# Throwaway products in TensorE's waits between attention and expert 0, an earlier output store, and copies shared with VectorE

## The diff under test

Batches of products of 128x128 by 128x512 on data that is there anyway, whose results nobody reads, are put at eight places of TensorE's program. The store of tile 6's output rows gets a function of its own, which waits for the sum alone and is issued ahead of the transpose of tile 6's halves. Tile 6's halves are cut ahead of the first weight cut, the low one by VectorE instead of GpSimd. Of tile 7's two transposed halves VectorE copies the second. VectorE's work on the masks is reordered. The slot weights go to bank 3 alone, and the wait for them stands ahead of the second half of the up products.

```diff
@@ -279,7 +279,8 @@
         gathered = [[sem(f"gathered{c}{t}") for t in range(DK)] for c in range(2)]
         selT_in = [sem(f"selT_in{c}") for c in range(2)]
         ident_ready = sem("ident_ready")
-        att_turned, attT_out, x1_turned, x1T_out = (sem(n) for n in ("att_turned", "attT_out", "x1_turned", "x1T_out"))
+        att_turned, attT_out, x1_turned = (sem(n) for n in ("att_turned", "attT_out", "x1_turned"))
+        x1T_out = [sem(f"x1T_out{l}") for l in range(2)]
         weights_made, weights_full, weights_ready = (sem(n) for n in ("weights_made", "weights_full", "weights_ready"))
         rows_turned, rows_out = ([sem(f"{n}{l}") for l in range(2)] for n in ("rows_turned", "rows_out"))
         gate_full, up_full, tanh_ready = sem("gate_full"), sem("up_full"), sem("tanh_ready")
@@ -390,6 +391,10 @@
                 sp.wait_ge(x1_cut, j + 1)
                 passed()
                 sp.dma_start(x1_rows[bass.ds(j * P, P), :], x1_hl.rearrange("p l d -> p (l d)")).then_inc(rows_stored, 16)
+
+            def add_to_output(j, last=0):
+                sp.wait_ge(x1_added, j + 1 + last)
+                passed()
                 sp.dma_start(out_rows[bass.ds(j * P, P), :], x1).then_inc(stored, 16)
 
             def store_rows(j):
@@ -397,6 +402,8 @@
                 passed()
                 sp.dma_start_transpose(tok_T[:, :, bass.ds(j * P, P)], x1_hl.rearrange("p l d -> p (l d)")).then_inc(x1T_in, 16)
                 keep_rows(j)
+                if not isinstance(j, int):
+                    add_to_output(j)
 
             def transpose_tile(i, first, after_rows):
                 for h in range(H):
@@ -424,9 +431,11 @@
             transpose_tile(1, False, False)
             with sp.Fori(2, QT) as i:
                 transpose_tile(i, False, True)
+            add_to_output(QT - 2)
             store_rows(QT - 2)
             load_weights(0, 0, [2])
             keep_rows(QT - 1)
+            add_to_output(QT - 1, 1)
 
             def transpose_selected(i, par):
                 for t in range(DK):
@@ -668,7 +677,6 @@
                 attention_tile(i, True, True)
             attention_tile(QT - 1, True, False)
             unpack(QT - 1, 14)
-            rows_low(QT - 2)
 
 
             def gather(i, par):
@@ -860,8 +868,8 @@
 
             act.wait_ge(exp_done, H * QT)
             exp_logits(0)
+            cut_rows(QT - 2)
             cut_weights(0, 0, 0)
-            cut_rows(QT - 2)
             act.wait_ge(att_ready, 2 * QT)
             nc.scalar.activation(att_hl[:, 1, 0, :], att[:, 256:512], ACT.Copy).then_inc(att_hi, 1)
             for l in range(2):
@@ -870,10 +878,9 @@
                                      ).then_inc(attT_out, 1)
             cut_weights(0, 0, 1)
             cut_rows(QT - 1)
-            for l, b in enumerate(X1_BANKS):
-                act.wait_ge(x1_turned, l + 1)
-                nc.scalar.activation(tok_T[:, DK * l:DK * l + DK, (QT - 1) * P:QT * P], bank(b).rearrange("p (k t) -> p k t", k=DK), ACT.Copy
-                                     ).then_inc(x1T_out, 1)
+            act.wait_ge(x1_turned, 1)
+            nc.scalar.activation(tok_T[:, 0:DK, (QT - 1) * P:QT * P], bank(X1_BANKS[0]).rearrange("p (k t) -> p k t", k=DK), ACT.Copy
+                                 ).then_inc(x1T_out[0], 1)
             exp_logits(1)
             act.wait_ge(dist_ready, 2)
             nc.scalar.activation(g_fb[:, :, :], g_dist[:, :, :], ACT.Exp, scale=-1.0 / 0.3).then_inc(dist_exp, 1)
@@ -1177,13 +1184,19 @@
                 own.mark(nc.vector.scalar_tensor_tensor(zone, inh, GOLDEN_LOWER, zone, ALU.is_ge, ALU.mult))
                 own.link(nc.vector.scalar_tensor_tensor(ahead, diff, 0.0, lower_tri[:, :, :].unsqueeze(1).to_broadcast(shape), ALU.is_equal, ALU.mult))
 
-            def members(n):
-
-                diff, ahead, zone, has, rank, best = (v[:, GATED[n]] for v in (g_diff, g_ahead, g_zone, g_has, g_rank, g_best))
+            def count_nearer(n):
+
+                diff, ahead, zone, has = (v[:, GATED[n]] for v in (g_diff, g_ahead, g_zone, g_has))
                 own.mark(nc.vector.tensor_reduce(has, zone, AX.X, ALU.max))
                 own.link(nc.vector.scalar_tensor_tensor(ahead, diff, 0.0, ahead, ALU.is_lt, ALU.add))
-                own.link(nc.vector.tensor_reduce(rank, ahead, AX.X, ALU.add))
-                own.link(nc.vector.scalar_tensor_tensor(best, rank, 2.0, has.unsqueeze(2).to_broadcast(list(rank.shape)), ALU.is_lt, ALU.is_gt))
+
+            def rank(n):
+                own.link(nc.vector.tensor_reduce(g_rank[:, GATED[n], :], g_ahead[:, GATED[n]], AX.X, ALU.add))
+
+            def members(n):
+
+                zone, has, ranks, best = (v[:, GATED[n]] for v in (g_zone, g_has, g_rank, g_best))
+                own.link(nc.vector.scalar_tensor_tensor(best, ranks, 2.0, has.unsqueeze(2).to_broadcast(list(ranks.shape)), ALU.is_lt, ALU.is_gt))
                 nc.vector.tensor_tensor(mask[:, GATED[n], :], zone, best, ALU.add).then_inc(mask_ready, 1)
 
             var, y, t = ln_a[:, 0:1], ln_rstd[:, 0:1], ln_b[:, 0:1]
@@ -1197,6 +1210,7 @@
             nc.vector.tensor_scalar(ident, slot_row[:, 0:P], slot_now[:, 0:1], None, ALU.is_equal).then_inc(ident_ready, 1)
             invert_sums(QT - 1, 1)
             closeness(0)
+            rows_low(QT - 2)
             cut_weights(0, 0, 0)
             divide(QT - 1, 1)
             dve.wait_ge(att_hi, 2 * QT)
@@ -1212,14 +1226,20 @@
             own.link(nc.vector.tensor_scalar(var, ln1_mv[:, 1:2], LN_EPS, None, ALU.add))
             rsqrt(own, var, y, t)
             nc.vector.tensor_scalar(x1_norm, x1, ln1_mv[:, 0:1], y, ALU.subtract, ALU.mult).then_inc(x1_normed, 1)
+            count_nearer(0)
             rows_low(QT - 1)
+            rank(0)
+            dve.wait_ge(x1_turned, 2)
+            nc.vector.tensor_copy(tok_T[:, DK:2 * DK, (QT - 1) * P:QT * P], bank(X1_BANKS[1]).rearrange("p (k t) -> p k t", k=DK)).then_inc(x1T_out[1], 1)
             members(0)
             nc.vector.memset(masks[:, QT * E:QT * E + E], 0.0)
+            closeness(1)
+            compare(1)
+            count_nearer(1)
+            rank(1)
+            members(1)
             own.mark(nc.vector.tensor_copy(tok_w[:, :, :, 0], tokens(token[:, 1, :])))
             own.mark(nc.vector.tensor_copy(tok_w[:, :, :, 1], tokens(token[:, 2, :])))
-            closeness(1)
-            compare(1)
-            members(1)
             dve.wait_ge(count_full, 1)
             place, count = bank(1)[:, 0:QT * E].rearrange("p (t e) -> p t e", t=QT), bank(1)[:, QT * E:QT * E + E]
             own.link(nc.vector.tensor_tensor(g_tmp[:, :, :], place, tokens(token[:, 0, :]), ALU.subtract))
@@ -1244,7 +1264,7 @@
             own.link(nc.vector.tensor_copy(tok_w[:, :, :, 3], g_tmp[:, :, :]))
             nc.vector.tensor_tensor(tok_w[:, :, :, 4], g_tmp[:, :, :], tok_w[:, :, :, 3], ALU.subtract).then_inc(weights_made, 1)
             dve.wait_ge(weights_full, 1)
-            nc.vector.tensor_reduce(slot_w[0][:, :], psum[:, 0:DK, 0:3], AX.X, ALU.add).then_inc(weights_ready, 1)
+            nc.vector.tensor_reduce(slot_w[0][:, :], bank(3)[:, 0:3 * DK].rearrange("p (s c) -> p s c", c=3), AX.X, ALU.add).then_inc(weights_ready, 1)
             for t in range(DK):
                 dve.wait_ge(rows_turned[1], t + 1)
                 nc.vector.tensor_copy(x_sel_T[0][:, t, DK:2 * DK, :].rearrange("p k t -> p (k t)"), bank(5 + 2 * (t % 2))
@@ -1462,8 +1482,11 @@
                 attention_tile(i, False)
             def logits(n):
                 for t in range(GATED[n].start, GATED[n].stop):
-                    if n:
-                        pe.wait_ge(*((x1T_in, 16 * (QT - 1)) if t == QT - 2 else (x1T_out, 2)))
+                    if t == QT - 2:
+                        pe.wait_ge(x1T_in, 16 * (QT - 1))
+                    if t == QT - 1:
+                        for l in range(2):
+                            pe.wait_ge(x1T_out[l], 1)
                     ins = product(bank(LOGIT_BANKS[n])[:, t * E:t * E + E], lambda a, c: tok_T[:, a * DK + c, t * P:t * P + P],
                                   lambda b, c: wr_hl[:, b, c, :])
                 ins.then_inc(logits_full, 1)
@@ -1480,16 +1503,24 @@
                     ins = nc.tensor.matmul(out[:, c * P:c * P + P], rows[:, c * P:c * P + P], ident, start=True, stop=True)
                 ins.then_inc(turned, 1)
 
+            def keep_busy(b, n):
+
+                for _ in range(n):
+                    nc.tensor.matmul(bank(b), key_parts[:, 0, 0:P], key_parts[:, 0, 0:512], start=True, stop=True)
+
+            pe.wait_ge(att_taken, 2 * QT - 1)
+            keep_busy(6, 8)
             for h in (H, H + 1):
                 values(QT - 1, h - (7 if h % 2 else 5), True)
-            pe.wait_ge(att_taken, 2 * QT - 1)
             pe.wait_ge(x1T_in, 16 * (QT - 2))
             logits(0)
+            pe.wait_ge(scores_taken, 2 * H * QT)
+            keep_busy(2, 9)
             for h in (H + 2, H + 3):
```

(11 more changed lines are left out.)

## What the kernel has to compute

```python
x = x + xattn(layernorm(x), ctx)         # x: 2 x 512 x 512, ctx: 2048 rows; 16 heads of 32
#   q, k, v rounded to 8 bits; softmax rounded to 8 bits; out @ Wp + bp
h = layernorm(x)
inh = sigmoid(h @ Wr / temperature)      # 8 experts
w = exp(-abs(inh - 1/e) / 0.1) * in_zone(inh)      # or, with no expert in the zone,
w = where(no_expert, top2(exp(-abs(inh - 1/e) / 0.3)), w); w /= sum(w)
for e in range(8):
    y += w[:, e] * ((silu(h @ Wg[e]) * (h @ Wu[e])) @ Wd[e])
return x + y
```

## Where the time went without the edit

| | before |
|---|---|
| median of 3 runs (lowest, highest) | 784.59 us (784.04, 788.09) |
| the profiled execution: time, span | 785.25 us, 783.2 us |
| granted clock of TensorE, mean | 0.925 |
| busy: PE, DVE, ACT, POOL | 80%, 75%, 58%, 48% |
| PEclk in slices 24 to 28 of 40 (470 to 568 us), in tenths | 6, 5, 8, 9, 9 |

### Profiler output for the unedited kernel

One profiled execution on the slowest core, in us unless ns is written; L12 is line 12 of the kernel. 1 busy time (PEld: TensorE's weight loads), 2 busy tenths in 40 slices (PEclk: granted clock), 3 DMA queues, 4 the chain that ended last, 5 costly groups with the idle time before them and its releaser, 6 DMA issues. The chain is left out here.

```text
span 783.2 us, 16026 instructions
## 1 busy us (share of the span) xinstructions
PE 626.7 (80%) x5025; PEld 300.6 (38%) x5025; DVE 591.1 (75%) x1117; ACT 453.3 (58%) x528; POOL 377.4 (48%) x409
## 2 busy tenths in 40 slices
PE   2999899675877677677767665389999999999993
PEld 1434333032434333343434344254444444444441
DVE  4787697898999999999999997665637447465430
ACT  4243238486888988898988885234435334444321
POOL 2355341744567676767676754204433453344403
PEclk9999999697898999998999996589999999999997
DMA  8967847799998989898989898437797796967704
GB/s 237 280 137 165 188 77 140 133 150 231 178 162 156 203 161 198 166 200 159 204 155 203 166 203 160 133 123 144 211 239 163 211 246 151 246 151 189 136 10 56
DMA packets 333643, 133.52 MB, mean 170 GB/s; under 512 B 307876, under 2 KB 307876, under 8 KB 333608
## 3 DMA queue, kind: packets, MB, share of 16 engines
q1 hardware_dynamic: 326440, 116.32, 68.8%
q0 software_dynamic: 7168, 16.78, 10.6%
HBM read 44.33 MB, written 12.58 MB: 73 GB/s over the span
## 5 line engine op out<-in xcount | busy, mean ns | idle before, releaser
L833 ACT ACTIVATE work<-spare,exp_bias 128x2048 uint8<-128x2048 f32 (+1 forms) x128 | 256.2, 2002 | 51.9 <-DVE exp_bias L1119 46.8
L1112 DVE TENSOR_SCALAR_CACHE_REDUCE spare<-psum,q_step_now,s_first 128x1024 f32<-128x1024 f32 x128 | 173.9, 1366 | 0.0
L1112 DVE TENSOR_SCALAR_CACHE_REDUCE spare<-psum,q_step_now 128x1024 f32<-128x1024 f32 x128 | 167.7, 1313 | 4.8 <-PE psum L1442 3.4
L577 POOL CAST work<-work 128x2048 int16<-128x2048 uint8 x64 | 120.7, 1892 | 87.2 <-DMA work<-work 68.9
L1442 PE MATMUL psum<-keys_region,work 128*128 128x512 f16 x256 | 92.3, 462 | 53.3 <-DVE spare L1112 50.7
L1442 PE MATMUL psum<-keys_region,bias_hl 128*128 128x512 f16 x256 | 80.6, 399 | 36.8 <-DVE spare L1112 36.4
L680 POOL DMA_INDIRECT work<-x_rows,slot_tok x32 | 50.2, 1567 | 107.2 <-DVE slot_w L1271 78.1
L1405 PEld LDWEIGHTS psum<-values_region,work 128*128 128x128 f16 x2048 | 71.2, 98 | 52.9 <-DMA work<-work 20.1
L692 POOL DMA_INDIRECT out_dram<-keys_region,slot_tok x32 | 50.4, 1576 | 83.9 <-ACT keys_region L906 76.4
L1332 PE MATMUL psum<-work,spare 128*128 128x512 f16 (+1 forms) x396 | 85.6, 377 | 1.7 <-DVE work L1250 1.7
L1405 PE MATMUL psum<-values_region,work 128*128 128x32 f16 x2048 | 72.4, 179 | 14.6 <-DMA work<-work 14.5
(11 more groups left out here) (200 smaller groups left out, 938.2 us busy)
## 6 DMA issues: line engine op xcount, KB each, us to landing
spare<-in_L_ffn_Wg_dram SPq DMA_DIRECT2D x8, 1024.0 KB, 5.5
spare<-in_L_ffn_Wu_dram SPq DMA_DIRECT2D x8, 1024.0 KB, 7.7
spare<-in_L_ffn_Wd_dram SPq DMA_DIRECT2D x8, 1024.0 KB, 13.4
work<-in_ctx_dram SPq DMA_DIRECT2D x4, 1024.0 KB, 6.0
work<-work SPq DMA_TRANSPOSE x187, 3.8
token_region<-in_L_xattn_Wkv_dram SPq DMA_DIRECT2D x2, 1024.0 KB, 7.6
resid<-in_x_dram SPq DMA_DIRECT2D x2, 1024.0 KB, 8.2
x_rows<-work SPq DMA_DIRECT2D x8, 256.0 KB, 2.2
```

Of the source, the lines that this page charges most:

```text
L577: nc.gpsimd.tensor_copy(p_T_int[h % 4 // 2], pair_bytes[h % 4 // 2]).then_inc(unpacked, 1)
L833: nc.scalar.activation(p_int[h % 4], scores, ACT.Exp, bias=exp_bias[:, h % 4:h % 4 + 1], scale=-1.0, accum_out=p_sum[:, h:h + 1]).then_inc ...
L1112: nc.vector.tensor_scalar(staged[h % 4][:, 1024 * c:1024 * c + 1024], psum[:, 2 * slot:2 * slot + 2, :].rearrange("p b k -> p (b k)"), q_s ...
```

## A guess before measuring

No engine was taken as full between the last scores and expert 0; a chain of short steps across engines bounds it. Terms 2.9 + 0.7 + 2.8 = 6.4 us, taken as 6.0: likeliest 778.6 us, range 776.2 to 782.5.

## On the chip

New time over old: 0.9955, so close to no change.

| | before | after |
|---|---|---|
| median (lowest, highest) of 20 runs each | 785.16 us (782.83, 788.24) | 781.55 us (779.28, 785.79) |
| ratio to before, 95% interval | | 0.9955 (0.994 to 0.9971) |
| the profiled execution: time, span | 785.25, 783.2 us | 779.50, 777.7 us |
| granted clock, mean | 0.925 | 0.951 |

The change makes the kernel faster by 0.45%, 3.6 us between the medians. The two profiled executions differ by more, 5.75 us: the one of after lies 0.2 us above its kernel's lowest, the one of before at its kernel's median.

The account below looks back on a forecast made before the run.

Parts of the forecast that it names:

- the shared copy: VectorE's share of tile 7's copies: brings nothing, as its low copy ends where ScalarE's second one did.
- Expert 0's start at full clock: Expert 0's chain from 509.08 to 516.29 us: TensorE's 1.03, 2.72 and 1.91 us halve, saving 2.8 us less a bit.
- The earlier sum: VectorE's addition of tile 7's projection: can start near 484.4 instead of 487.27 us, 2.9 us earlier.
- the wait of 4.12 us: Before tile 7's sum: VectorE's add is held 4.12 us by the transfer of tile 6's output row.
- Each batch ends inside its wait: Throwaway products in TensorE's waits: 0.22 us each at full clock, so every batch finishes within its wait.
- taken to dip once: TensorE's clock: may dip once, so 6.0 us was taken instead of the sum of 6.4.
- The turning of tile 7, its logits and the counting: Steps between tile 7's sum and expert 0's list: the clock saves 0.3, 0.25 and 0.15 us, 0.7 in the sum.
- The shift passes to the end: From 516.29 us in expert 0: clock already full, products follow without a gap, so the gain reaches the kernel's end.
- within 0.5%: Whole kernel: time within 0.5% of the old one, chance 0.21.
- faster by over 0.5%: Whole kernel: more than 0.5% faster than the old one, chance 0.75.

## Afterwards

### Why the prediction held, and where it gave too much

The main cause of the measured gain is twofold. TensorE's clock is up when expert 0 begins, so that the chain from the second turn of gathered rows to the second product takes 4.87 us instead of 7.21; and tile 6's halves can no longer be held up on GpSimd, which in one of two traces of the old kernel delayed tile 7's sum by 2.7 us. The first is shown by every trace with and without products. The second is shown for one execution of the old kernel; that it is what the median gains beside the clock is argued. Runs with one part each put them at about equal worth: with the products but tile 6's work in the old order the kernel came to 0.9976 of the old time, with all else but no products to 0.9977, and with the whole change to 0.9955 (3.6 us). The interval of each part only just leaves out 1.0, and the shared copy and the reordered masks are in both runs, so the halves are rough.

The kept traces, in us; the start is VectorE's first step behind the last scores, and "product" is the second product of expert 0:

| kernel, time of the profiled execution | start to tile 7's sum | start to product | product to the end |
|---|---|---|---|
| old, 785.25 (held up) | 16.6 | 45.7 | 266.9 |
| old, 782.01 (not held up) | 14.0 | 43.0 | 266.7 |
| changed, 779.50 | 14.4 | 40.7 | 266.8 |
| changed, 783.26 | 14.5 | 40.9 | 269.7 |
| changed, without any products, 783.24 | 14.0 | 44.2 | 266.4 |
| changed, tile 6's work in the old order, 780.75 | 14.3 | 40.4 | 268.9 |
| changed, tile 6's output store late, 780.84 | 15.4 | 42.6 | 266.5 |
| changed, with only the 17 products behind expert 0's list, 781.62 | 14.0 | 41.1 | 268.7 |

Up to the second product the change gains 4.8 to 5.0 us against the held-up execution and 2.1 to 2.3 us against the other. Without products it is 1.5 us faster than the one and 1.1 us slower than the other (0.9 us of that in the second gathered tile, which came late there), so in these traces what is not clock pays only against the held-up execution. With the products and tile 6's work in the old order, not held up, the stretch is as short as with the whole change.

Point by point:

- Expert 0's start at full clock was forecast to save 2.8 us less a bit. It saved 2.3, as TensorE's steps in it fell from 5.66 us to 3.14 and not to half: in all five traces with products the chain takes 4.87 to 4.89 us, in all three without 7.14 to 7.21. This is the surest part. The Trainium skill, "TensorE: Matmul & The Clock Gate", section "What's actually happening", says that the throttled clock is the default and that activity releases it. The runs agree: the granted clock was 1.00 when the gathered rows were turned, with only the 17 products behind expert 0's list as with all 66, and 0.50 with none.
- The earlier sum was forecast to bring 2.9 us, with the late store of tile 6's output row named as the cause. Against the trace at hand it came 2.7 us earlier, 2.3 us when counted from VectorE's first step behind the scores. But a second trace of the same old kernel has no such wait. There the execution took 782.01 us instead of 785.25. What decides is whether GpSimd's low half (1.15 us alone, 3.19 us when held) or VectorE's weight cut goes first when GpSimd's cast ends. The prediction took the wait of 4.12 us for a property of the kernel; it belongs to one of two orders, and how often each comes up was not measured. Under "SBUF: two separate sides" of "SBUF — State Buffer" the Trainium skill describes an exclusive lock on a pair of ports that GpSimd shares with VectorE, for VectorE's operations with two SBUF inputs among others: whichever starts first holds it, and the other blocks fully. The rows agree, as the weight cut, which reads two SBUF tensors, lasts 3.91 us beside the cast and 2.28 us where nothing runs on GpSimd.
- "Each batch ends inside its wait" failed in part, as the clock, taken to dip once, fell twice in the first trace. The batch of 11 took 4.6 us at half clock and not 2.4, since the clock had fallen after 496 us, and the products of the slot weights behind it began at 503.47 though VectorE had the weights ready at 502.35. That cost the path little: the second gathered tile was turned 5.3 us after the gather was issued, and 5.7 us after it in the old kernel's second trace. In the kernel with the store put back, a batch of 9 took 4.0 us and did hold up the counting.
- The early products, the 49 ahead of expert 0's list, have a cost that was not foreseen. With them tile 7's last attention transpose lands after 6.0 to 6.3 us, without them after 4.4, four traces against four; in one pair of kernels they are the only difference. Counted from VectorE's first step after the scores, the sum starts after 14.4 and 14.5 us in the two traces of the changed kernel, and after 14.0 us with only the 17 late products, those behind the list, and in the undisturbed trace of the old kernel. Thus the full clock of the projection is given back. The early products earn part of it again behind the sum, so that the second product starts 0.2 to 0.4 us sooner with them than without.
- The turning of tile 7, its logits and the counting were forecast to save 0.7 us by the clock, and the shared copy to bring nothing. The 0.7 us did not come: the first gather is issued 16.1 us behind the sum in both traces of the changed kernel (500.69 against 484.56 in the first) and in both of the old one (503.42 against 487.27). Where these steps ran mostly at half clock in the new order, without products or with the late ones alone, it was 16.4 to 16.5 us. So the clock was worth 0.3 us here, and the new order costs as much: from the sum to tile 7's logits it takes 7.5 us at half clock, against 7.15 in the old kernel, and 7.3 in the changed kernel in spite of the higher clock.
- "The shift passes to the end" is the step that takes most from the usual execution. It does in two of five traces with products. In the other three TensorE waits once, 1.9 to 2.1 us, in expert 1 or 2 for the transposes of the gathered rows. The transposes for expert 1 take 10.7 to 12.3 us in the five and 9.3 to 9.7 us in the three without products. In two executions of the changed kernel the way from the second product to the end is 266.8 us without such a wait and 269.7 us with it (779.5 and 783.3 us in all).

So 6.0 us were forecast and 3.6 measured: the range held the time, though the gain of 0.45% lies in "within 0.5%", to which 0.21 was given, and not in "faster by over 0.5%", to which 0.75 was. The excess is the hold-up taken for certain, the 0.7 us that the new order ate up, 0.5 us too much for expert 0, and the shift that does not always arrive. What stays open: why the transposes slow down, by 2 us beside the early products and again some 20 us after the last product; why the kernel with the late 17 products alone has the lowest median, 0.9928 of the old time; and why the kernel with only the output store put back measured 0.9999, where its trace shows no wait for the store. For the store at once with the halves cut in the old order there is no time.

### What to carry to other kernels

Throwaway products pay where they stand right ahead of dense work that would start at the lower clock: for expert 0's start 17 of them behind the list did as much as 66 spread over all waits (4.88 us against 4.87), and beside the early 49 a transpose that the path needed landed later (6.0 to 6.3 us against 4.4). Before a wait is put down to a kernel, look at a second trace of the same kernel: here a wait of 4.1 us was there in one and absent in the other, with 3.2 us between their times. And follow a gain past its stage, since the next experts' gathers and transposes had less slack than the stage in front suggested.

### What the runs showed of the hardware

- A transfer's time depended on what TensorE did: the same transposing transfer took 4.4 us where TensorE ran few products and 6.0 to 6.3 us beside throwaway products. The Trainium skill, "SBUF — State Buffer", section "SBUF: two separate sides", holds that a DMA cannot be slowed by a compute operation. These traces differ from it, four against four, and the measurement decides, though what slows the transfer was not isolated.
- A step of 0.21 us on VectorE lasted 1.92 us while GpSimd's cast of 1.89 us ran, and the 2.28 us weight cut lasted 3.28 to 3.91 us beside GpSimd's work; which of the waiting operations went first differed between two executions of one kernel.
- A product of 128x128 by 128x512 took 0.23 us at a granted clock of 1.00 (13 in 2.97 us) and 0.42 to 0.43 us at 0.50 (11 in 4.61 to 4.69 us).
